# Output projection of the last batch split in two halves in other PSUM banks, and scores moved behind the value products at batch ends

**Trace summary.** How to read it: one execution, slowest core, us unless ns; L and a number is a source line. 1 busy time by engine, 2 the same in 40 slices (tenths; PEclk the granted TensorE clock), 3 DMA queues, 4 the chain that set the end, 5 groups by cost and what they waited for, 6 DMA issues and landing times. The chain is left out here.

```text
span 1390.1 us, 35676 instructions
## 1 busy us (share of the span) xinstructions
PE 1136.6 (82%) x14369; PEld 686.3 (49%) x14369; DVE 860.2 (62%) x2181; ACT 804.7 (58%) x1337; POOL 224.4 (16%) x238
## 2 busy tenths in 40 slices
PE   6539979377788979889786489999999999999976
PEld 5325767122233333333334246666666666666665
DVE  6771131324577868677667526777777777777785
ACT  1203334077777777777771126666666666666674
POOL 3006200102111120111101001212121212121221
PEclk9999999688999999999995599999999999999998
DMA  9301301000000000000000023232323232222220
GB/s 271 85 0 40 82 20 36 13 1 13 3 15 8 7 14 0 14 8 7 15 1 15 0 57 84 66 71 64 70 64 71 64 70 64 68 67 69 65 52 8
DMA packets 179553, 60.46 MB, mean 43 GB/s; under 512 B 145256, under 2 KB 176338, under 8 KB 179408
## 3 DMA queue, kind: packets, MB, share of 16 engines
q1 hardware_dynamic: 177360, 54.71, 15.9%
q0 software_dynamic: 2048, 3.71, 1.0%
HBM read 33.30 MB, written 25.56 MB: 42 GB/s over the span
## 5 line engine op out<-in xcount | busy, mean ns | idle before, releaser
L966 ACT ACTIVATE probs<-ps 128x1024 f32<-128x1024 f32 x256 | 252.7, 1030 | 21.5 <-PE ps L806 20.9
L820 PE MATMUL ps<-probs,v_aug 128*32 128x512 f32 x1024 | 145.8, 643 | 1.3 <-ACT probs L966 0.8
L1553 POOL TENSOR_TENSOR att<-att,att_mem 128x512 f32<-128x512 f32 x56 | 71.5, 1276 | 390.0 <-DVE att_mem L1617 390.0
L806 PE MATMUL ps<-qk_t 32*128 32x512 f16 x512 | 97.3, 401 | 44.3 <-ACT probs L966 41.5
L806 PEld LDWEIGHTS ps<-qk_t 32*128 32x128 f16 x512 | 23.3, 91 | 181.5 <-ACT probs L966 109.0
L500 ACT ACTIVATE x<-ps,b_t 128x512 f32<-128x512 f32 (+2 forms) x88 | 50.3, 585 | 100.4 <-PE ps L446 99.2
L1500 ACT ACTIVATE att_t<-ps 64x256 f32<-64x256 f32 x256 | 95.9, 375 | 12.2 <-PE ps L1424 7.5
L1505 ACT ACTIVATE prob<-prob 128x512 f32<-128x512 f32 x64 | 40.4, 631 | 80.2 <-DVE prob L1589 80.2
L1517 ACT ACTIVATE sk<-ps 128x512 f32<-128x512 f32 x64 | 38.2, 597 | 72.7 <-PE ps L1353 72.1
L1334 PE MATMUL ps<-xn_t_all,wq_t 128*64 128x256 f32 x512 | 70.6, 397 | 8.7 <-ACT att_t L1500 3.6
L1585 DVE TENSOR_REDUCE smax<-ps 128x8 f32<-128x512 f32 x64 | 44.2, 690 | 49.9 <-PE ps L1347 49.9
(11 more groups left out here) (272 smaller groups left out, 2406.5 us busy)
## 6 DMA issues: line engine op xcount, KB each, us to landing
vd<-v_stage SPq DMA_DIRECT2D x256, 64.0 KB, 2.0
v_rows<-vd SPq DMA_DIRECT2D x256, 64.0 KB, 2.5
xs<-zeros SPq DMA_DIRECT2D x1, 2240.0 KB, 10.5
rows<-xs SPq DMA_DIRECT2D x7, 320.0 KB, 5.0
ys<-rows SPq DMA_DIRECT2D x7, 320.0 KB, 2.5
x<-in_L_attn_x SPq DMA_DIRECT2D x8, 256.0 KB, 4.6
x_b<-in_L_attn_x SPq DMA_DIRECT2D x8, 256.0 KB, 2.9
out<-x_all SPq DMA_DIRECT2D x32, 64.0 KB, 2.1
```

Of the source, the lines that this page charges most:

```text
L806: mm = pe.matmul(bank[2 * (m % 2) + k], qk_t[rows_j, g, 1, kb * P:(kb + 1) * P], qk_t[rows_j, g, 0, :], start=True, stop=True)
L820: mm = pe.matmul(bank[4][32 * j:32 * j + 32, :], v_aug[:, kb, g * HG + j, :], probs0[:, (m - 1 + j // 2) % 4, j % 2 * TOK:(j % 2 + 1) * TO ...
L966: act.activation(probs0[:, m % 4, :], ps[:, 2 * (m % 2):2 * (m % 2) + 2, :].rearrange("p a n -> p (a n)"), ACT.Exp, scale=SCALE0).then_inc ...
L1553: g.tensor_tensor(att[:, m % 2], att[:, m % 2], att_mem[:], ALU.add).then_inc(a.att_done, 1)
```

**Timings so far.**

- time, median of 3 runs: 1392.96 us (1390.5 to 1395.71)
- the profiled execution: 1391.78 us, its span 1390.1 us
- mean granted TensorE clock in it: 0.942
- TensorE matmul busy: 1136.6 us (82%)
- VectorE busy: 860.2 us (62%)
- ScalarE busy: 804.7 us (58%)
- GpSimd busy: 224.4 us (16%)
- output projection (line 1432), 512 matmuls: 64.2 us busy
- value products (line 1409) of the last batch: from about 1324 to 1372 us of the span

**Task.**

```python
def step(carry, seg):
    mem, z = carry
    q, k, v = seg
    sq = jax.nn.elu(q) + 1.0
    sk = jax.nn.elu(k) + 1.0
    z = z + sk.sum(axis=-2, keepdims=True)
    scores = jnp.einsum('bhsd,bhtd->bhst', q, k) * scale
    att_dot = jnp.einsum('bhst,bhtv->bhsv', jax.nn.softmax(scores, axis=-1), v)
    att_mem = jnp.einsum('bhsd,bhdv->bhsv', sq, mem) / jnp.einsum('bhsd,bhdv->bhsv', sq, z)
    mem = mem + jnp.einsum('bhsd,bhsv->bhdv', sk, v)
    att = gate * att_mem + (1.0 - gate) * att_dot
    y = att.reshape(B, SEG, H * DV) @ Wout.T
    return ((mem, z), y)
...
out = x + y * silu(ffn)
```

**Modification.** For the last batch (m from 57 on) the projection of a pair is done in two halves of four matmuls each, one per segment, in front of that segment's value products; it is written to bank 1 (the last pair of all to bank 2) instead of bank 7, and the gate's spread no longer waits for its scaling. VectorE scales and finishes these rows behind `softmax_values`. In the tail the second half of the last but one pair stands between the last gate spread and the last memory rows, and VectorE scales the memory ahead of these rows. Separately, at the last segment of batches 0 to 6 `scores(m + 1)` stands behind `values(m)`.

```diff
--- before.py
+++ after.py
@@ -1274,6 +1274,12 @@
 
             return m // NSEG * (NSEG - 1) + m % NSEG
 
+        IN_BANK_7 = (SEGMENTS - NSEG) // 2 - 2
+        Y_PARTS = range(CH // 4), range(CH // 4, CH // 2)
+
+        def y_bank(i):
+            return 7 if i <= IN_BANK_7 else 1 if i < TILE_PAIRS - 1 else 2
+
         def has_memory(m):
             return 0 <= m < SEGMENTS and m % NSEG > 0
 
@@ -1365,7 +1371,7 @@
                     pe.wait_ge(a.diag_done, rows_so_far(m))
                     if rows_so_far(m) > 1:
                         pe.wait_ge(a.att_mem_done, rows_so_far(m) - 1)
-                    if m >= 3:
+                    if 3 <= m < SEGMENTS - NSEG:
                         pe.wait_ge(a.y_scaled, (m + 1) // 2 - 1)
                     for q in range(4):
                         rows_q = slice(q * 32, (q + 1) * 32)
@@ -1425,13 +1431,16 @@
                                           att[:, m % 2, 2 * j:2 * j + 2, :].rearrange("p g c -> p (g c)"), ident[:])
                     mm.then_inc(a.a_turned, 1)
 
-                def out_rows_of(i):
+                def out_rows_of(i, pieces=range(CH // 2)):
 
                     pe.wait_ge(a.att_t_done, 8 * (i + 1))
-                    for c in range(CH // 2):
-                        mm = pe.matmul(bank[7][:, 0:P], att_t[:, i % 2, c].rearrange("p m g u -> p (m g u)"), wo_t[:, c, :],
+                    if i > IN_BANK_7:
+                        pe.wait_ge(a.y_scaled, i)
+                    for c in pieces:
+                        mm = pe.matmul(bank[y_bank(i)][:, 0:P], att_t[:, i % 2, c].rearrange("p m g u -> p (m g u)"), wo_t[:, c, :],
                                        start=(c == 0), stop=(c == CH // 2 - 1))
-                    mm.then_inc(a.y_done, 1)
+                    if pieces[-1] == CH // 2 - 1:
+                        mm.then_inc(a.y_done, 1)
 
                 for p in range(len(FILLS_OF)):
                     if p >= len(FIRST_BANKS):
@@ -1462,18 +1471,23 @@
                         if m >= 2:
                             pe.wait_ge(a.att_t_done, 4 * (m - 1))
                         fill(b + 1, A_SEGMENT * n + 1)
-                    if m + 1 < SEGMENTS:
+                    if m + 1 < SEGMENTS and not (filling and n == NSEG - 1):
                         scores(m + 1)
+                    if m >= SEGMENTS - NSEG + 1:
+                        out_rows_of((m - 3) // 2, Y_PARTS[(m - 3) % 2])
                     values(m)
+                    if filling and n == NSEG - 1:
+                        scores(m + 1)
                     if filling:
                         pe.wait_ge(a.kept_act, kept_by_act(b + 1, A_SEGMENT * n))
                         fill(b + 1, A_SEGMENT * n + 2)
                     if m:
                         turn_att(m - 1)
-                    if m >= 3 and m % 2 == 1:
+                    if 3 <= m < SEGMENTS - NSEG and m % 2 == 1:
                         out_rows_of(m // 2 - 1)
                 last = SEGMENTS - 1
                 spread_gate(last)
+                out_rows_of(TILE_PAIRS - 2, Y_PARTS[1])
                 memory_rows(last)
                 turn_att(last)
                 out_rows_of(TILE_PAIRS - 1)
@@ -1651,7 +1665,7 @@
                     v.wait_ge(a.y_done, i + 1)
                     if i:
                         v.wait_ge(a.out_done, i)
-                    v.scalar_tensor_tensor(y_ffn[:], ffn_all[:, i, :], 0.5, bank[7][:, 0:P], ALU.mult, ALU.mult).then_inc(a.y_scaled, 1)
+                    v.scalar_tensor_tensor(y_ffn[:], ffn_all[:, i, :], 0.5, bank[y_bank(i)][:, 0:P], ALU.mult, ALU.mult).then_inc(a.y_scaled, 1)
 
                 def finish_rows(i):
                     v.wait_ge(a.y_scaled, i + 1)
@@ -1667,14 +1681,14 @@
                 less_maximum(0)
                 for m in range(SEGMENTS):
                     b, n = m // NSEG, m % NSEG
-                    if m >= 4 and m % 2 == 0:
+                    if 4 <= m <= SEGMENTS - NSEG and m % 2 == 0:
                         scale_rows(m // 2 - 2)
                     if has_memory(m - 1):
                         scaled_memory(m - 1)
                     v.wait_ge(a.exp_k_done, m + 1)
                     v.scalar_tensor_tensor(sk[:].rearrange("p j c -> p (j c)"), bank[K_TURNED], 1.0, sk[:].rearrange("p j c -> p (j c)"),
                                            ALU.add, ALU.max).then_inc(a.sk_done, 1)
-                    if m >= 4 and m % 2 == 0:
+                    if 4 <= m <= SEGMENTS - NSEG and m % 2 == 0:
                         finish_rows(m // 2 - 2)
                     if has_memory(m - 1):
                         memory_values(m - 1)
@@ -1682,12 +1696,15 @@
                     if m + 1 < SEGMENTS:
                         less_maximum(m + 1)
                     softmax_values(m)
+                    if m > SEGMENTS - NSEG and m % 2 == 0:
+                        scale_rows(m // 2 - 2)
+                        finish_rows(m // 2 - 2)
                     if b + 1 < BATCH:
                         keep_v(b + 1, n)
                     if has_memory(m):
                         positive_q(m)
+                scaled_memory(SEGMENTS - 1)
                 scale_rows(TILE_PAIRS - 2)
-                scaled_memory(SEGMENTS - 1)
                 finish_rows(TILE_PAIRS - 2)
                 memory_values(SEGMENTS - 1)
                 scale_rows(TILE_PAIRS - 1)
```

**Outcome.** New time over old: 0.9955, so close to no change.

| | before | changed |
|---|---|---|
| time, median (9 runs each, same chip) | 1393.72 us | 1387.0 us |
| range | 1390.5 to 1399.12 us | 1383.71 to 1391.75 us |
| ratio, 95% interval | | 0.9955 [0.994, 0.9969] |
| profiled execution, time / span | 1391.78 / 1390.1 us | 1391.75 / 1390.0 us |
| busy in the page: TensorE, VectorE, ScalarE | 1136.6, 860.2, 804.7 us | 1144.1, 859.6, 805.4 us |

The kernel became faster by 0.45%, about 6.3 us by the ratio. From there to the end it is 555.5 us before and 550.5 us after.

The account below looks back on a forecast made before the run. The prediction took the last batch to be bound by a loop through TensorE, ScalarE and VectorE; savings of 3.2 + 1.9 + 2.1 = 7.2 us took 1392.96 to 1385.8 us, range 1382 to 1390.5 us.

Parts of the forecast that it names:

- the higher of the chances: Whole kernel: 0.50 for faster by over 0.5%, against 0.46 for within 0.5% and 0.04 for slower by over 0.5%.
- its three terms: Savings of 3.2 us in the last batch's three pairs, 1.9 us in the tail and 2.1 us at seven batch ends.
- Three pairs of segments: Last batch: half products move into TensorE's waits, each pair goes from 13.90 to about 12.8 us, saving about 3.2 us.
- VectorE's two small operations: Last batch: VectorE's scaling and finishing stay in the loop, 0.29 us each, counted whole, 0.57 us a pair.
- The tail: After the loop: the last gate spread's wait for product and scaling goes, about 0.5 us is given back, 1.9 us saved.
- The seven batch ends: Values move into TensorE's 1.30 us wait for copied Q; VectorE limits the gain to about 0.3 us each, 2.1 us total.
- The strongest way to slower: Last batch: halves wait for turned attention, 1 us in each of seven segments, about 1398 us; slower by over 0.5%: 0.04.

Follow-up runs that it names:

- a second one: The changed kernel run once more as it is, paired with the kernel before (1393.73 us): 1388.08 us, ratio 0.996 [0.9945, 0.9974].

**Why the prediction was right in its path and a little high in its sum.**

The change was forecast to save 7.2 us (1385.8 us, range 1382 to 1390.5); it saved about 6.3 us by the first comparison (1387.0 us, ratio 0.9955 [0.994, 0.9969]) and 5.6 us by a second one (1388.08 us, ratio 0.996 [0.9945, 0.9974]). Both times lie inside the range, and the saving is under the 0.5% that had been given the higher of the chances. That the forecast came this close is partly luck: its three terms were together 0.9 us too small for an undisturbed run, and it left out stalls that cost 3 to 4 us more in the traces of the changed kernel than in that of before; the two errors cancel in part.

The main cause of the gain is that TensorE's work was moved into waits that it already had. In the last batch the loop is TensorE, ScalarE and VectorE in turn, with 0.97 us of waiting ahead of each segment's value products while 1.95 us of output projection stood elsewhere on TensorE's part of the loop. Half a product in each such wait brings an undisturbed pair of segments from 13.90 to 12.70 us; VectorE is then busy 11.86 of 12.70 us (10.74 before), the most of all engines. The last batch's part alone, without the batch ends, made the kernel faster by 0.33% [0.15%, 0.51%]. With the product whole and back behind the values, and all else as changed, the kernel took 1393.31 us and the gain was gone.

Point by point:

- Three pairs of segments were to go from 13.90 to 12.8 us each and save 3.2 us. The second of the three, which no stall touched, went from 13.90 to 12.70 us, and the first from 14.19 to 12.76 us. The half product delayed the odd segment's values by 0.08 us, where 0.1 us was allowed. VectorE's two small operations (0.29 us each) were counted whole, and are paid nearly whole, as forecast: TensorE waits 0.82 instead of 0.32 us for VectorE ahead of the memory rows, and 12.70 us is 0.54 us over twice the even segment's 6.08 us. The row quoted for VectorE being nearly without idle time was from a batch end and did not show it for these segments; the trace of the changed kernel does.
- The step that failed is in this same term: it took all three pairs as undisturbed. The three pairs together took 42.65 us before, and 42.87 and 42.03 us in the two traces of the changed kernel, a loss of 0.2 us and a gain of 0.6 us instead of 3.2 us. In the third pair TensorE stands still, in segments 61 and 62, at the same two operations in all three traces of kernels with this last batch, 0.29 to 0.84 and 1.52 to 2.07 us long, and in the two traces with 1.80 us and more the granted clock then falls to its lower level for some 3 us. In the two traces of the changed kernel that cost 4.7 and 3.9 us, against 0.7 us before. From the second layer's first probabilities to the end these traces are only 5.0 and 4.9 us shorter than that of before, where the terms as measured add to 8.1 us. The medians saved 6.3 and 5.6 us, so a typical execution probably loses less than these two.
- The stalls are the supply of instructions. With 16 more instructions ahead of them in TensorE's stream, one moved by 8 entries, each a weight load and a matmul, another was gone and a third appeared, with the time unchanged (0.9958 against 0.996). And all 22 stops of over 0.25 us in the middle of a group, in eight traces, end 1.29 to 1.61 us behind the landing of the latest 16 KB packet on the instruction queue, where only 4 to 5% of all entries start. The Trainium skill, page Runtime: NRT & Kernel Launch, section Instruction fetch mechanics, has an engine's instructions refilled by DMA in blocks of 16 KiB, the cost of crossing one "mostly hidden". The trace agrees with the block (1.70 MB in 104 packets on the instruction queue, 16 KB each) and with "mostly" (85 of these packets in the second layer, and 3 such stops in the first trace of the changed kernel), but where the cost is not hidden it is up to 2.07 us here.
- The tail was to save 1.9 us: 1.95 + 0.47 us of product and scaling gone from ahead of the last spread of the gate, and 0.5 us given back by the other half product. Measured 21.36 - 19.41 = 1.95 us, but by luck, as both sizes were off. From the start of the last values to the spread it takes 3.17 us less, not 2.42, since the turn of the attention behind these values no longer waits for GpSimd either (0.80 us before). Given back were 1.13 us, by which the values start later, since the half product ahead of them waits 0.67 us for ScalarE's copies of the turned attention.
- The seven batch ends were to save 0.3 us each, 2.1 us in all, limited by VectorE and not by the 0.47 us of the values. Measured 0.36 us each, 2.55 us in all, with VectorE's idle time down from 0.27 us to none. Done alone, this reordering had a ratio of 0.9985 [0.9969, 1.0].
- The strongest way to slower was that the first halves wait for the turned attention and every value product slips. In the undisturbed pair the values started 1344.67 - 1342.98 = 1.69 us behind the scores' start, against 1.61 us (1343.97 - 1342.36) before: 0.08 us of slip. This did not happen in the loop; the wait for the turned attention came once, 0.67 us at the last segment of all, which has no scores ahead of the half product.

Could it have been the other bank, and the wait on VectorE's scaling that it frees? Not in the loop: with bank, freed wait, VectorE's order and the batch ends kept, but the product whole and behind the values, the kernel took 1393.31 us (ratio 0.9991 [0.9973, 1.001]), and a pair 14.32 us. In the tail these three together are worth 0.49 of the 1.95 us. By the program, the other bank is what makes the place possible, since the halves of one sum are one segment apart (6.17 us in the trace) while the gate's spread writes bank 7 between them; no run tried the halves in bank 7.

Is the split worth it? The product whole and ahead of the values takes 13.39 us a pair and 20.4 us in the tail, 2.1 us for three pairs and 1.0 us in the tail more than in halves, but the kernel's time was 1388.46 us (ratio 0.996 [0.9939, 0.9981]), the same within the intervals. Its one trace has no stall in the last segments. That faster use of the instructions is what makes the stalls longer fits this, and the smaller stall of before (0.69 us), but was not isolated: place in the code and speed changed together.

**What to carry to other kernels.**

Look for a wait that returns in every turn of a loop, measure it (0.97 us here), and move into it a piece of independent work of that length from the same engine; a piece twice as long gives the surplus back (13.39 against 12.70 us). Before counting the whole wait as gain, ask which engine is next to be the limit: at the batch ends VectorE had 0.27 us to give, and 0.36 of the 0.69 us came. In a long unrolled program, leave room in the sum for stalls in the middle of a group marked "issue", and hold their ends against the packets of the instruction queue. Compare kernels from a common point of the trace: here two spans were equal to 0.1 us while the stages from that point on were 5 us shorter. And check a term that comes out right for two errors that cancel, as in the tail here.

**What the runs showed of the hardware.**

- TensorE can stand still for up to 2.07 us inside a group of equal matmuls with no semaphore to wait for, at a place fixed by the code: 14 and 6 entries before the ends of the same two groups in three traces of two kernels. 16 instructions put ahead of it (35701 against 35685 in the trace) moved one such place by 8 entries, each a weight load and a matmul.
- All 22 such stops of over 0.25 us in the second layer, in eight traces, ended 1.29 to 1.61 us behind the landing of the latest 16 KB packet on the instruction queue; the packets themselves took 0.88 to 1.69 us.
- The granted clock fell behind three of these stalls, of 2.07, 1.80 and 1.28 us (from 1.00 to 0.58 of full speed over 4 us from 0.5 us behind the first; the third followed 0.84 us of waiting), while it stayed at 1.00 after one of 1.52 us. It also fell once in the last batch without such a stall, with the product whole behind the values: 0.68 from 1330 to 1335 us, behind 5 us in which TensorE was busy 2.85 us. At the lower level, 1.2 instead of 2.4 GHz, the group of 32 value products took 1.15 instead of 0.70 us. The Trainium skill, page TensorE: Matmul & The Clock Gate, section What's actually happening, knows the same two levels and calls the lower one the default of an engine that has been idle; the trace agrees on the levels.
- Splitting a sum in two has a price on TensorE: from start to start of the next group each half of 8 entries takes 1.11 us in front of the value products (1343.56 to 1344.67), and the whole of 16 takes 1.98 us at the same place and 1.78 us in front of the key turn (1345.09 to 1346.87). The halves, 6.17 us apart with other matmuls in other banks between them, are the better choice in the loop only because each stands in a wait.
